# Mask chain of a gated decoder stage: taps stored in three parts, band-matrix blur, earlier multiplications

**Trace summary.** The page is one execution under the profiler, slowest core; times in us unless marked ns, Lnnn a source line. Parts: engine busy times, 40 slices in busy tenths (PEclk is TensorE's granted clock), DMA queues, the critical chain, the costliest instruction groups (busy, mean ns, idle before and its releaser), DMA issues. The chain is left out here.

```text
span 2160.0 us, 24848 instructions; the slowest of 8 cores (2123.4 to 2160.0 us)
## 1 busy us (share of the span) xinstructions
PE 1417.6 (66%) x5764; PEld 641.9 (30%) x5764; DVE 1413.8 (65%) x1804; ACT 1160.4 (54%) x1450; POOL 1036.6 (48%) x578
## 2 busy tenths in 40 slices
PE   7599456666666666378565664553435799368696
PEld 3399211111111111033450110221224344145373
DVE  5442269999999999579415996567335765555353
ACT  1343279999999999468325894521321222133534
POOL 4332089999999999033106980232113454221020
PEclk9799789999999999789676997887556899679676
DMA  8643760060040200396423014201113401432423
GB/s 136 129 105 83 182 83 1 1 79 1 2 78 1 31 10 1 84 190 136 75 53 59 1 20 91 45 5 36 28 22 85 111 18 46 84 85 68 103 54 93
DMA packets 229523, 135.81 MB, mean 63 GB/s; under 512 B 127252, under 2 KB 207816, under 8 KB 228616
## 3 DMA queue, kind: packets, MB, share of 16 engines
q1 hardware_dynamic: 229384, 134.23, 30.4%
HBM read 89.08 MB, written 45.11 MB: 62 GB/s over the span
## 5 line engine op out<-in xcount | busy, mean ns | idle before, releaser
L1652 POOL TENSOR_TENSOR ag_D<-ag_X 128x2048 f32<-128x2048 f32 (+23 forms) x245 | 706.8, 2910 | 184.9 <-DMA ag_X<-h 154.4
L1722 PE MATMUL ag_slot<-ag_S,ag_w 128*128 128x512 bf16 x1248 | 376.6, 384 | 235.3 <-DVE ag_J L1766 188.5
L1766 DVE TENSOR_TENSOR ag_J<-ag_J,ag_slot 128x1024 f32<-128x1024 f32 x300 | 353.1, 1217 | 31.6 <-PE ag_slot L1722 25.2
L1776 DVE SCALAR_TENSOR_TENSOR ag_J<-ag_slot,ag_J 128x1024 f32<-128x1024 f32 (+16 forms) x433 | 360.9, 887 | 2.0
L1689 ACT ACTIVATE ag_slot<-ag_D 128x1024 f32<-128x1024 f32 x312 | 320.4, 1028 | 58.7 <-DVE ag_J L1776 43.1
L1674 ACT ACTIVATE ag_A<-ag_D 128x2048 f32<-128x2048 f32 x156 | 295.6, 1895 | 2.7 <-POOL ag_D L1652 1.7
L1722 PEld LDWEIGHTS ag_slot<-ag_S,ag_w 128*128 128x128 bf16 x1248 | 78.5, 96 | 590.1 <-issue 589.6
L1715 PE MATMUL ag_dist<-ag_A,ag_given 128*32 128x512 f32 x1248 | 171.7, 621 | 4.8 <-ACT ag_A L1674 2.1
L731 PE MATMUL dc_mids<-dc_v,dc_w_sum 128*128 128x512 f32 (+4 forms) x264 | 111.9, 575 | 71.9 <-POOL dc_v L714 51.9
L2089 POOL TENSOR_TENSOR gr_x<-gr_y,gr_x 128x512 f32<-128x512 f32 x21 | 31.8, 1516 | 193.7 <-DVE gr_y L2153 193.7
L1681 ACT ACTIVATE ag_S<-ag_dist,ag_limit 128x512 bf16<-128x512 f32 x156 | 118.6, 760 | 0.0
(11 more groups left out here) (310 smaller groups left out, 2374.6 us busy)
## 6 DMA issues: line engine op xcount, KB each, us to landing
ag_X<-h SPq DMA_DIRECT2D x8, 1024.0 KB, 15.7
xj<-ag_J SPq DMA_DIRECT2D x8, 1024.0 KB, 10.7
cpe_band<-in_band SPq DMA_DIRECT2D x10, 616.0 KB, 4.6
gr_hj<-h SPq DMA_DIRECT2D x21, 256.0 KB
gr_hj<-xj SPq DMA_DIRECT2D x21, 256.0 KB
gr_j<-xj SPq DMA_DIRECT2D x21, 256.0 KB
gr_x<-hx SPq DMA_DIRECT2D x42, 128.0 KB
cpe_x<-hx SPq DMA_DIRECT2D x48, 104.7 KB
```

Of the source, the lines that this page charges most:

```text
L1652: pool.tensor_tensor(self.tile_part(self.d[u % self.DEPTH][:], u, piece), self.span(g, axis, there, there + hi - lo), self.span(g, axis, l ...
L1722: mm = self.nc.tensor.matmul(self.slot[v % self.SLOTS][:, b, :], self.w[:, weights + 2 * h + b, :], self.s[u % 3][:], start=False, stop=Tr ...
L1766: dve.tensor_tensor(best, best, new, ALU.max).then_inc(self.dve_steps, 1)
L1776: dve.scalar_tensor_tensor(out=best, in0=self.slot_part(v, lo, hi), scalar=-1.0, in1=best, op0=ALU.mult, op1=ALU.max)\
```

**Timings so far.**

| | before |
| --- | --- |
| time, median of 3 runs | 2152.17 us (2148.01 to 2174.54) |
| the profiled execution: its time / its span | 2161.61 us / 2160.0 us |
| spans of the 8 cores | 2123.4 to 2160.0 us |
| mean granted TensorE clock, cores 0-3 / 4-7 | 0.868 / 0.853 |
| busy: PE / DVE / ACT / POOL | 1417.6 / 1413.8 / 1160.4 / 1036.6 us |
| HBM | 62 GB/s over the span |

**Reference program.**

```python
logit1 = _conv(x, mask1_w, 1) + mask1_b                # 64 channels -> 1, 3x3
p1 = sigmoid(logit1)
m1 = p1 * (p1 >= 0.5)
nm1 = _conv(m1, _gauss_kernel(sigma1[0]), 1)           # 3x3 blur of one channel
out1 = relu(_bn(_conv(x, conv1_w, 1), ...)) * nm1
# nm2 in the same way from x, mask2_w, sigma2
out2 = _bn(_conv(out1, conv2_w, 1), ...) * nm2
return relu(out2 + x)
```

**Modification.**

- The taps are stored in three parts, each as soon as ScalarE has copied it, in a DRAM layout in which one row holds all 18 products. Two loads bring them back, with the rows that belong together on one partition and three row shifts side by side. Two additions over the row shifts and two over the column shifts give the logits.
- The blur is six matmuls with band matrices, which VectorE makes beforehand from a new constant, `neighbours`, and the Gauss weights. The DRAM tensor `gates` and its loads are gone. ScalarE copies the blurred masks from PSUM.
- VectorE sums the taps one unit sooner, and two of the five multiplications of the first gated convolution stand a unit sooner. The store of the first two parts stands ahead of the load of the last convolution's weights in SyncE's order.
- The first weights are loaded ahead of everything else. Rows of the lower level are loaded into both halves of the partitions by one DMA where there were two. Only the borders of `held_a` and `held_b` are zeroed.

```diff
+TAP_ROWS = [(0, 15), (15, 30), (30, 38)]
...
+def both_halves(t):
+
+    return bass.AP(tensor=t.tensor, offset=t.offset, ap=[[0, 2]] + list(t.ap))
...
+        if u == first[GATED_CONV] + 2:
+            blur_at = len(order)
+            order.append(("blur", 0))
...
-    low_count = lambda u: 16 * sum(2 * (1 + at_top(e) + at_end(e)) for e in with_skip if e <= u and e % 2 == u % 2)
+    low_count = lambda u: 16 * sum((1 + at_top(e) + at_end(e)) for e in with_skip if e <= u and e % 2 == u % 2)
...
-                for e in range(2):
-                    sp.dma_start(t[half(e), lo - begin:hi - begin, :], src[:, lo:hi, :]).then_inc(low_loaded[u % 2], 16)
-                    if top:
-                        sp.dma_start(t[half(e), 0:1, :], src[:, 0:1, :]).then_inc(low_loaded[u % 2], 16)
-                    if end:
-                        sp.dma_start(t[half(e), L - 1:L, :], src[:, hi - 1:hi, :]).then_inc(low_loaded[u % 2], 16)
+                sp.dma_start(t[:, lo - begin:hi - begin, :], both_halves(src[:, lo:hi, :])).then_inc(low_loaded[u % 2], 16)
+                if top:
+                    sp.dma_start(t[:, 0:1, :], both_halves(src[:, 0:1, :])).then_inc(low_loaded[u % 2], 16)
+                if end:
+                    sp.dma_start(t[:, L - 1:L, :], both_halves(src[:, hi - 1:hi, :])).then_inc(low_loaded[u % 2], 16)
...
+            load_weights(0)
             load_low(0)
             load_slab(0)
-            load_weights(0)
             load_slab(1)
             load_weights(1)
             load_slab(2)
             sp.dma_start(tap_w[:], a.mask_w).then_inc(tap_w_loaded, 16)
             sp.dma_start(mask_b[:], a.mask_b).then_inc(tap_w_loaded, 16)
+            sp.dma_start(bands_of[:], a.neighbours).then_inc(tap_w_loaded, 16)
...
+            def store_taps(e):
+                sp.wait_ge(tapped, TAP_CHUNKS[e][-1] + 1)
+                lo, hi = TAP_ROWS[e]
+                to = taps.rearrange("(r f) q w -> f q r w", f=2)
+                for f in range(2):
+                    rows = tap_out[18 * f:18 * f + 18].rearrange("q (r w) -> q r w", w=SIDE)[:, lo:hi, :]
+                    sp.dma_start(to[f, :, lo:hi, :], rows).then_inc(taps_stored, 16)
+
+            store_taps(0)
+            store_taps(1)
             load_weights(LAST_CONV)
-
-
-            sp.wait_ge(tapped, 10)
-            to = taps.rearrange("t k (r h) w -> h (t k) r w", h=2)
-            for f in range(2):
-                rows = tap_out[18 * f:18 * f + 18].rearrange("q (r w) -> q r w", w=SIDE)
-                sp.dma_start(to[f, :, 0:PAIRS, :], rows).then_inc(taps_stored, 16)
-            sp.wait_ge(taps_stored, 32)
-            for k, (dh, dw) in enumerate(TAPS):
-                sp.dma_start(shifted[k], taps[k, :, dh:dh + GATE_ROWS, dw:dw + S0].rearrange("m h w -> h m w")).then_inc(shifts_loaded, 16)
-            sp.wait_ge(gate_step, 10)
-            sp.dma_start(gates[:, 1:GATE_ROWS + 1, :].rearrange("m h w -> h m w"), kept).then_inc(kept_stored, 16)
-            sp.wait_ge(kept_stored, 16)
-            for dh in range(3):
-                sp.dma_start(turned[dh], gates[:, dh:dh + GATE_ROWS, :].rearrange("m h w -> h m w")).then_inc(turned_loaded, 16)
-            for k in range(2):
-                sp.wait_ge(blurred[k], 9)
-                sp.dma_start(gated[k], blur[:, k, :]).then_inc(gated_stored[k], 16)
-            sp.wait_ge(gated_stored[0], 16)
+            store_taps(2)
+            sp.wait_ge(taps_stored, 16 * 6)
+            R = 18 * SIDE
+            for e in range(2):
+                rows = bass.AP(tensor=taps.tensor, offset=taps.offset + e * R, ap=[[2 * R, PAIRS - 1], [R + 6 * SIDE, 3], [1, 6 * SIDE]])
+                to = near_taps[(PAIRS - 1) * e:(PAIRS - 1) * (e + 1)].rearrange("h d q w -> h d (q w)")
+                sp.dma_start(to, rows).then_inc(shifts_loaded, 16)
+            sp.wait_ge(blurred, 1)
+            sp.dma_start(gated.rearrange("k e i w -> (e i) k w"), blur).then_inc(gated_stored, 16)
+            sp.wait_ge(gated_stored, 16)
             for u in range(first[GATED_CONV], first[LAST_CONV]):
                 load_mul(u, 0)
-            sp.wait_ge(gated_stored[1], 16)
             for u in range(first[LAST_CONV], NU + 2):
...
-            pool.memset(held_a[:], 0.0).then_inc(held_zeroed, 1)
-            pool.memset(held_b[:], 0.0).then_inc(held_zeroed, 1)
+            pool.memset(held_a[:, 0, :], 0.0).then_inc(held_zeroed, 1)
+            for t, at in ((held_a, 1), (held_b, 0)):
+                for w in (0, SIDE - 1):
+                    pool.memset(t[:, at:, w:w + 1], 0.0).then_inc(held_zeroed, 1)
...
+            def blur_gates():
+                free(blur_at)
+                pe.wait_ge(bands_made, 8)
+                pe.wait_ge(gate_step, 6)
+                for k in range(2):
+                    for dw in range(3):
+                        last = mm(mids[blur_at % RING][0:GATE_ROWS, k, 0:S0], band[k][abs(dw - 1)][:], kept[:, k, dw:dw + S0],
+                                  start=(dw == 0), stop=(dw == 2))
+                last.then_inc(blur_summed, 1)
+
             for kind, e in order:
                 if kind == "unit":
                     convolve(e)
+                elif kind == "blur":
+                    blur_gates()
...
+                if u == first[GATED_CONV] + 1:
+                    act.wait_ge(gate_step, 5)
+                    for k in range(2):
+                        act.activation(gate[:, k], logit[:, k], ACT.Sigmoid, bias=mask_b[0:GATE_ROWS, k:k + 1]).then_inc(gate_made, 1)
                 if u == first[GATED_CONV] + 2:
-                    act.wait_ge(gate_step, 9)
-                    for k in range(2):
-                        act.activation(gate[:, k], shifted[0][:, k], ACT.Sigmoid, bias=mask_b[0:GATE_ROWS, k:k + 1]).then_inc(gate_made, 1)
+                    act.wait_ge(blur_summed, 1)
+                    act.activation(blur, mids[blur_at % RING][0:GATE_ROWS, :, 0:S0], ACT.Copy).then_inc(blurred, 1)
...
+            def make_bands():
+                dve.wait_ge(tap_w_loaded, 48)
+                for k in range(2):
+                    for e in range(2):
+                        at = lambda c: n.gauss[0:GATE_ROWS, 2 * c + k:2 * c + k + 1]
+                        dve.tensor_scalar(band[k][e][:], bands_of[:, 1, :], at(e + 1), None, ALU.mult).then_inc(bands_made, 1)
+                        dve.wait_ge(bands_made, 4 * k + 2 * e + 1)
+                        stt(out=band[k][e][:], in0=bands_of[:, 0, :], scalar=at(e), in1=band[k][e][:], op0=ALU.mult, op1=ALU.add)\
+                            .then_inc(bands_made, 1)
+
+            def sum_taps():
                 dve.memset(kept, 0.0).then_inc(gate_step, 1)
-                dve.wait_ge(shifts_loaded, 16 * 9)
-                for k in range(1, 9):
-                    dve.wait_ge(gate_step, k)
-                    dve.tensor_tensor(shifted[0], shifted[0], shifted[k], ALU.add).then_inc(gate_step, 1)
-
-            def keep_open_gates(dve):
+                dve.wait_ge(shifts_loaded, 16 * 2)
+                dve.tensor_tensor(near_taps[:, 0], near_taps[:, 0], near_taps[:, 1], ALU.add).then_inc(gate_step, 1)
+                dve.wait_ge(gate_step, 2)
+                dve.tensor_tensor(near_taps[:, 0], near_taps[:, 0], near_taps[:, 2], ALU.add).then_inc(gate_step, 1)
+                dve.wait_ge(gate_step, 3)
+                dw = lambda k: near_taps[:, 0, 2 * k:2 * k + 2, k:k + S0]
+                dve.tensor_tensor(logit, dw(0), dw(1), ALU.add).then_inc(gate_step, 1)
+                dve.wait_ge(gate_step, 4)
+                dve.tensor_tensor(logit, logit, dw(2), ALU.add).then_inc(gate_step, 1)
+
+            def keep_open_gates():
                 dve.wait_ge(gate_made, 2)
                 stt(out=kept[:, :, 1:S0 + 1], in0=gate, scalar=0.5, in1=gate, op0=ALU.is_ge, op1=ALU.mult).then_inc(gate_step, 1)
-
-            def blur_gates(dve):
-                dve.wait_ge(turned_loaded, 16 * 3)
-                for q, (dh, dw) in enumerate(TAPS):
-                    c = abs(dh - 1) + abs(dw - 1)
-                    for k in range(2):
-                        w = n.gauss[0:GATE_ROWS, 2 * c + k:2 * c + k + 1]
-                        x, o, done = turned[dh][:, k, dw:dw + S0], blur[:, k, :], blurred[k]
-                        if q == 0:
-                            dve.tensor_scalar(o, x, w, None, ALU.mult).then_inc(done, 1)
-                        else:
-                            dve.wait_ge(done, q)
-                            stt(out=o, in0=x, scalar=w, in1=o, op0=ALU.mult, op1=ALU.add).then_inc(done, 1)
 
             clear_wide(0)
...
+                if u == first[FINAL_CONV] + 1:
+                    make_bands()
+                if u == first[GATED_CONV] + 1:
+                    sum_taps()
+                    keep_open_gates()
+                if u == first[LAST_CONV] - 2:
+                    multiply(first[GATED_CONV])
+                    multiply(first[GATED_CONV] + 1)
```

(70 more changed lines are left out.)

**Effect.** The kernel now needs 0.57% more time.

| | before | after |
| --- | --- | --- |
| time, median | 2150.09 us (4 runs, 2146.98 to 2174.54) | 2160.68 us (4 runs, 2159.93 to 2163.65) |
| ratio after to before | | 1.0057, 95% interval 1.0037 to 1.0076 |
| spans of the 8 cores in the profiled execution | 2123.4 to 2160.0 us | 2143.2 to 2158.9 us |

In some executions the cores of one die show a lower TensorE clock and longer spans: the ratio is formed without them, so it is not quite the quotient of the two medians, and the profiled execution of before is one of them (cores 4 to 7 at 0.853 against 0.868), so the two spans that stand at the head of the two pages, 2160.0 and 2158.9 us, must not be compared. What can be compared is the length of the decoder itself, from VectorE's first memset in it to its first memset in the wavelet layer that follows, on all eight cores.

The account below looks back on a forecast made before the run. The mask chain, not arithmetic, was taken to set the gated layer's end: 58.8 us becoming about 27 saves 32, of which 24 stay after costs. With 6 at the beginning, 30 us: 2152 - 30 = 2122 us, range 2108 to 2136.

Parts of the forecast that it names:

- The low-row loads save an issue each in four units, about 3 us together: Decoder's beginning: loads of lower-level rows, whose wait is part of 7.73 us, save one issue in each of four units, about 3 us.
- The two tap loads take about 4 us in place of 19.3: Mask chain of the gated layer: nine loads took 19.3 us from first issue to first addition; two should take about 4.
- The last convolution's weights, now behind the second tap store, cost about 5 us: Before the mask chain: VectorE, without a wait for these weights today, should stand about 5 us and delay the chain.
- The wait for the first weights goes, which is worth about 3 us: Decoder's beginning: the 4.33 us wait for weights should go, but the second weights hold up part, so 3 us are saved.
- The last part of the store takes 3.5 us, and matmuls replace the gates' round trip and the blur: Mask chain: store 10.0 us to about 3.5; gates' round trip (about 11) and blur (about 4.5) become about 6.
- The bands cost about 2 us, the later multiplications about 1: Gated layer, against the saving: making bands costs about 2 us, multiplications moved behind units yet to finish about 1.
- The strongest way to slower: Gated layer: VectorE waits for earlier taps and late weights, later units stall, the blur's PSUM turn holds TensorE; end 2158 us.

**Why the prediction was wrong.**

The time was forecast as 2122 us, 30 us faster than the kernel before, and is 2160.7, slower by 10.6. The main cause is the load of the lower level's rows in the decoder levels. The change made it one DMA whose outermost dimension counts 2, and such a load runs on two of the 16 DMA engines, at 49 GB/s where the same rows had moved at 246. With this edit alone the kernel before took 2161.8 us against 2145.5. The second cause is of the same kind: the two loads that bring the products of the taps back have 37 rows outermost and run on one engine, which takes nearly all that the shorter mask chain should have gained.

- **The low-row loads save an issue each in four units, about 3 us together.** This step failed, in sign and size, and it alone makes the kernel slower than before. One DMA for both halves of the partitions means fewer issues, but two engines: 288 KB take 11.9 us from issue to use, where two DMAs had taken 4.8. In the kernel before, this edit alone cost 18.7 us of decoder and 16.3 us of time (2161.78 against 2145.52 us). Undone in the kernel after, it gave back 20.3 us of decoder (329.2 to 308.9), and the kernel took 2143.8 us. With two DMAs as before, a leading 2 and no step of zero, the cost was of the same size: 2160.0 against 2140.3 us on another chip. The prediction read a wait of VectorE of 7.73 us at such a unit and counted only the issues that would be saved in it; how the transfer is spread over the engines was not asked.
- **The two tap loads take about 4 us in place of 19.3.** They took 30.3; this step failed too. The estimate went by the number of DMAs and not by the engines: with 37 rows outermost, the loads ran at 25 GB/s with a share of 0.07, one engine of 16. Cut into 32 and 5 rows, they took at most 6.4 us, and the stretch up to the first multiplication by the masks fell by 22.9 us (103.2 to 80.3). This is where the gain of the mask chain went.
- **The last convolution's weights, now behind the second tap store, cost about 5 us.** About right. VectorE waited 8.99 us for them on the slowest core. In the kernel with both loads repaired, loading the weights ahead of the second store made the decoder 3.6 us shorter (285.9 to 282.3); the time fell by 7.3 us, with overlapping intervals.
- **The wait for the first weights goes, which is worth about 3 us.** Right. It is gone, and the levels were 2.5 us shorter with the low rows loaded as before (99.7 to 97.2).
- **The last part of the store takes 3.5 us, and matmuls replace the gates' round trip and the blur.** Right: 3.4 us for the store, and 18.8 us from the first addition to the first multiplication where it was 29.5 and 19 were forecast.
- **The bands cost about 2 us, the later multiplications about 1.** Somewhat small, as far as it can be seen. VectorE spends 3.6 us on the bands (1782.71 to 1786.30), two of the eight operations taking 0.93 us in place of 0.25 to 0.29. The stretch after the first multiplication is 2.7 us longer; no run shows how much of that is the moved multiplications.
- **The strongest way to slower**, VectorE stalled for taps and weights in its fixed order and the blur holding TensorE, with 2158 us, is near the measured time by luck. VectorE did wait for the taps and the weights, but the tap wait came from a slow transfer and not from the order, and most of the loss lies in the decoder levels, which this path does not mention.

With both loads repaired, the rest of the change took 2124.8 us, 1.0% less than before (20.7 us below 2145.5), and the decoder was 25.0 us shorter. The prediction had 27 us for these parts, its 30 less the 3 of the row loads. So order and waits were read nearly rightly, and the two transfers that were priced by their number were not.

The Trainium skill, in the row on using all 16 engines of the table in the section "Rules for kernel authors" of the page "DMA: Bandwidth & Descriptors", warns that an outermost dimension of size c < 16, for instance a leading zero-stride broadcast of c copies, confines the DMA to at most c engines, and advises an outermost size that is a multiple of 16. The runs agree: an outermost count of 2 cost 16 us with a step of zero and about 20 us without, and 32 rows and 5 in place of 37 won 19 us of time (2143.82 to 2124.81).

**What to carry to other kernels.**

Before two DMAs are merged into one, or a layout is chosen for "fewer and larger" loads, look at the size of the outermost dimension on both sides. Here 37 and 2 ran at a share of one and of two engines of 16, 74 at about two, and 32 rows with 5 beside them at 0.55 of all. Cutting the 37 rows into a multiple of 16 and a rest cost two issues more (0.3 us each) and saved 24 us of transfer. In a profile, a DMA share of 0.07 or 0.15 over a whole wait is the sign, and an engine's wait for ScalarE or another engine is to be followed back to the load behind it.

**What was not expected of the hardware.**

- A load on few engines also holds up the issues behind it. The two skip-row DMAs behind the low-row load took 6.09 us to issue in the kernel after. In the kernel before, the same two took 1.27, and in the kernel after with the low rows in two DMAs again 1.28:

```profile
1686.42 1.27 SPq L593 DMA_DIRECT2D dc_arena<-skip  x2
```

  The store that comes next in that queue was therefore issued 6.2 us after the skip loads began, in place of 1.4 us, and the next unit's rows depend on it. With two DMAs of an outermost 2 without a step of zero the skip loads took 3.62 us to issue and the store behind them 5.52, so here too the count matters and not the step of zero. That may be why the wait of the fourth unit grew too (2.61 to 8.89 us), but no run parts it from the slow load of that unit itself.
- What one engine moves was nearly the same for quite different loads: 25 GB/s on one for pieces of 3120 bytes, and 49 on two for rows of the lower level. With pieces of 512 bytes, the 74-row loads of before reached only 40 GB/s on two.
- The slow rate is not the whole of the 11.9 us. At 49 GB/s the 288 KB would take 6.0 us (an estimate from these two numbers). The top row and the skip rows were issued right behind this load and shared its last microseconds; no run shows how much each adds.
